# Second attention: rows stacked by transfers instead of selector matmuls, and a unit's value matmuls in one block

## What was changed

- The selector matmuls, their copies on ScalarE, the four masked copies of keys on GpSimd and the selector matrix's load go. Instead SyncE issues 12 transfers for the keys and 12 for the queries of each unit, each of 8 rows of 512 floats, from the compact tensors to the stacked ones. The constant rows are filled once on GpSimd ahead of the first unit.
- A third and a fourth buffer of exponentials are added. The 16 value matmuls of a unit, four blocks before, now stand one after another at turn 1, behind the score tile 1 and the transposes of the maxima, one stage later than the exponentials.
- The projections of the next batch's queries and keys all stand at turn 13 of three stages. The expert weights' loads 1 to 3 of the second layer wait for the end of the attention, since a buffer of exponentials lies in their place.

```diff
+        STACKED = 3 * R * 16
...
+            def stack_keys(u):
+                b, g = u // NG, u % NG
...
+                for r in range(R):
+                    for n, part in enumerate((kc_hi, kc_lo, kc_hi)):
+                        row = 32 * r + n * HD
+                        sp.dma_start(km[u % 4][row:row + HD, r, :].bitcast(f32), part[g * HD:(g + 1) * HD, :].bitcast(f32)).then_inc(b_kd, 16)
+
+            def stack_queries(u):
...
+                if u >= 2:
+                    sp.wait_ge(b_qm, u - 1)
...
+                for r in range(R):
+                    for n, part in enumerate((qc_hi, qc_hi, qc_lo)):
+                        row, at = 32 * r + n * HD, g % 4 * 32 + r * HD
+                        sp.dma_start(qs[u % 2][row:row + HD, :].bitcast(f32), part[at:at + HD, g // 4, :].bitcast(f32)).then_inc(b_qd, 16)
+
+            for u in range(B * NG):
+                stack_keys(u)
+                stack_queries(u)
...
-            def key_copies(b, g):
-                pool.wait_ge(b_ks, b * NG + (g + 1))
-                for r in range(R):
-                    ins = nc.gpsimd.tensor_tensor(km[g % 4][:, r, :], ks, head_rows[:, r:r + 1].broadcast_to([P, S]),
-                                                  ALU.mult)
-                ins.then_inc(b_km, 1)
...
-            def stack_q(g):
-                nc.tensor.matmul(psum[:, 0, :], selq[:, 0, g % 4, :], qc_hi[:, g % NG // 4, :], start=True, stop=False)
-                nc.tensor.matmul(psum[:, 0, :], selq[:, 1, g % 4, :], qc_lo[:, g % NG // 4, :],
-                                 start=False, stop=True).then_inc(b_sq, 1)
...
-            def values(b, g, t):
...
+            def values(b, g, h):
+
+                pe.wait_ge(b_ex, b * (2 * NQ) + (g * 2 * QT + 4 * h + 4))
...
+                for t in (2 * h, 2 * h + 1):
+                    for r in range(R):
+                        ins = nc.tensor.matmul(psum[32 * r:32 * r + 32, 7, :], va[:, t, g % NG, :], pt[t][:, r, :],
+                                               start=(t == 0), stop=(t == QT - 1), tile_position=(0, 32 * r))
...
                         if front:
-                            pe.wait_ge(b_km, b * NG + (s + 1))
+                            pe.wait_ge(b_kd, b * (NG * STACKED) + (s + 1) * STACKED)
+                            pe.wait_ge(b_qd, b * (NG * STACKED) + (s + 1) * STACKED)
                     if front:
                         scores(b, s, i)
-                    if i in (0, 2) and s >= 2:
-                        values(b, s - 2, QT - 2 + i // 2)
...
                         maxima_t(b, s - 1)
+                    if i == 1 and s >= 2:
+                        values(b, s - 2, 0)
+                        values(b, s - 2, 1)
...
-                        if i in VALUED:
-                            values(b, s - 1, VALUED.index(i))
```

More of the change, by code:

```diff
@@ L33 @@
 AW1 = KH * (H + 2 * NG * HD) + KH * H + KH * (E1 + 1)
-NSELQ = 2 * 4 * P
-NSELK = 2 * NG * P
 NJ = T // P
@@ L41, with program @@
 BF = 6 + 3 + 2 * E1 + 2 * H
-def program(nc, x_in, aw0_in, aw1_in, sel_in, ws0_in, moe0_in, moe1_in, pad_in, const_in, bias_in, out):
+def program(nc, x_in, aw0_in, aw1_in, ws0_in, moe0_in, moe1_in, pad_in, const_in, bias_in, out):
     f32, f32r = mybir.dt.float32, mybir.dt.float32r
@@ L84, in program @@
         xn = [place(f"xn{l}", c, [P, TT, HX]) for l, c in enumerate((xn0, xn1))]
-        awr = [place("aw0", aw0, [P, 2 * AW0], f32r), place("aw1", aw1, [P, 2 * AW1 + NSELQ + NSELK], f32r)]
-        raw0, raw_sel = place("raw0", stg0, [P, AW0]), place("raw_sel", on1, [P, NSELQ + NSELK])
+        awr = [place("aw0", aw0, [P, 2 * AW0], f32r), place("aw1", aw1, [P, 2 * AW1], f32r)]
+        raw0 = place("raw0", stg0, [P, AW0])
         raw1 = [place("raw1_a", buf0 + 7176, [P, AWA]), place("raw1_b", aw1 + 2 * AW1, [P, AW1 - AWA])]
@@ L132, in program @@
         ident = const[:, 0:P]
-        kone = const[:, P:P + 1]
         low = [const[:, P + 1:P + 1 + E0 * E0], const[:, P + 1 + E0 * E0:CF0 - R]]
-        head_rows = const[:, CF0 - R:CF0]
+        max_rows = const[:, CF0 - R:CF0]
         before, ones = const[:, CF0:CF0 + P], const[:, CF0 + P:CF0 + 2 * P]
@@ L173, in program @@
         (w0_hi, w0_lo), _ = attention_weights(0, AW0, 3 * H, E0)
-        (w1_hi, w1_lo), take = attention_weights(1, AW1, H + 2 * NG * HD, E1 + 1)
-        selq = take(2, 4, P)
-        selk = take(2, NG, P)
+        (w1_hi, w1_lo), _ = attention_weights(1, AW1, H + 2 * NG * HD, E1 + 1)
         work_r0, work_f0 = place("work_r0", work0, [P, 12288], f32r), place("work_f0", work0 + 12288, [P, 3088])
@@ L197, in program @@
         va = tf(QT, NG, 32)
-        pt = [tf(R, S) for _ in range(2)]
+        pt = [tf(R, S) for _ in range(2)] + [place(f"pt{n + 2}", c, [P, R, S]) for n, c in enumerate((aw1 + 2 * AW1 + 1024, xt1 + 8192))]
         ot = tf(S)
@@ L201, in program @@
         rec = tf(QT * R)
-        ks = tf(S)
         lt = [place("lt0", buf0 + 5088, [P, B, S]), work_f1[:, 1536:1536 + T].rearrange("p (b t) -> p b t", b=B)]
@@ L256, in program @@
         b_pj, b_kv, b_hi, b_lo, b_vt, b_va = (sem(n) for n in ("b_pj", "b_kv", "b_hi", "b_lo", "b_vt", "b_va"))
-        b_sq, b_qs, b_sk, b_ks, b_sn, b_mx = (sem(n) for n in ("b_sq", "b_qs", "b_sk", "b_ks", "b_sn", "b_mx"))
+        b_qd, b_kd, b_sn, b_mx = (sem(n) for n in ("b_qd", "b_kd", "b_sn", "b_mx"))
         b_m1, b_m2, b_mt, b_qm, b_st, b_ex = (sem(n) for n in ("b_m1", "b_m2", "b_mt", "b_qm", "b_st", "b_ex"))
@@ L284, in turns @@
         def turns(s, following):
-            if following and s == NG - 1:
-                return {"maxima": 1, "project": 4, "stack_k": 7, "stack_q": 10, "outputs": 14}
+            never = QT * R
             if s == NG + 1:
[L289 to L292, removed]
+                return {"maxima": 1, "project": never, "values": 4, "outputs": 14}
+            if following and NG - 3 <= s < NG:
+                return {"maxima": 1, "project": 13, "values": never, "outputs": 11}
+            return {"maxima": 1, "project": never, "values": never, "outputs": 14}
+        STACKED = 3 * R * 16
         @block.sync
@@ L346, in _ @@
                 load_results(0, b, 1)
-                if b == 1:
-                    sp.dma_start(raw_sel[:], sel_in).then_inc(s_raw, 16)
+            def stack_keys(u):
+                b, g = u // NG, u % NG
+                if g == 0:
+                    sp.wait_ge(b_lo, 3 * b + (2 if b else 1))
+                if u:
+                    sp.wait_ge(b_kd, u * STACKED)
+                if u < 4:
+                    sp.wait_ge(b_km, u + 3)
+                else:
+                    sp.wait_ge(b_st, 2 * QT * (u - 3))
+                for r in range(R):
[3 more added lines that the diff above has]
+            def stack_queries(u):
+                b, g = u // NG, u % NG
+                if g % 4 == 0:
+                    sp.wait_ge(b_lo, 3 * b + (3 if g else 1 if b else 2))
+                if u:
+                    sp.wait_ge(b_qd, u * STACKED)
+                if u >= 2:
+                    sp.wait_ge(b_qm, u - 1)
+                else:
+                    sp.wait_ge(b_km, u + 1)
+                for r in range(R):
[5 more added lines that the diff above has]
+                stack_queries(u)
             def load_weights(n):
-                if n == 0:
-                    sp.wait_ge(b_sq, B * NG)
-                    sp.wait_ge(b_sk, B * NG)
+                if n == 1:
+                    sp.wait_ge(b_pv, 2 * B * NG)
                 if n >= 4:
@@ L473, in _ @@
             root(1, B - 1)
-            def key_copies(b, g):
-                pool.wait_ge(b_ks, b * NG + (g + 1))
-                for r in range(R):
-                    ins = nc.gpsimd.tensor_tensor(km[g % 4][:, r, :], ks, head_rows[:, r:r + 1].broadcast_to([P, S]),
-                                                  ALU.mult)
-                ins.then_inc(b_km, 1)
+            for n in range(2):
+                nc.gpsimd.memset(qs[n].bitcast(u32), 0).then_inc(b_km, 1)
+            for n in range(4):
+                nc.gpsimd.tensor_tensor(km[n], zero[:, 0:1].unsqueeze(2).broadcast_to([P, R, S]),
+                                        max_rows.unsqueeze(2).broadcast_to([P, R, S]), ALU.add).then_inc(b_km, 1)
             def chunk(n):
@@ L489, in _ @@
                 for g in range(NG):
-                    key_copies(b, g)
                     if b == 0 and g == 1:
@@ L805, in scores_t @@
                 ins.then_inc(b_st, 1)
-            def values(b, g, t):
-                pe.wait_ge(b_ex, b * (2 * NQ) + ((g * QT + t) * 2 + 2))
-                if t == 0 and g >= 1:
+            def values(b, g, h):
+                pe.wait_ge(b_ex, b * (2 * NQ) + (g * 2 * QT + 4 * h + 4))
+                if h == 0 and g >= 1:
                     pe.wait_ge(b_ot, b * NG + g)
-                if t == 0 and g % NG == 0:
+                if h == 0 and g % NG == 0:
                     pe.wait_ge(b_va, b + (g // NG + 1))
-                for r in range(R):
```

(97 more changed lines are left out.)

## The computation

```python
q = q.reshape(Bx, Sx, N_GROUPS, R, HEAD_DIM).transpose(0, 2, 3, 1, 4)   # N_GROUPS 8, R 4, HEAD_DIM 8
k = k.reshape(Bx, Sx, N_GROUPS, HEAD_DIM).transpose(0, 2, 1, 3)
v = v.reshape(Bx, Sx, N_GROUPS, HEAD_DIM).transpose(0, 2, 1, 3)
sim = jnp.einsum('bgrsd,bgtd->bgrst', q, k) / math.sqrt(HEAD_DIM)
attn = jax.nn.softmax(sim, axis=-1)
out = jnp.einsum('bgrst,bgtd->bgrsd', attn, v)
```

## The kernel as it stood

| | |
|---|---|
| three runs | 1258.24, 1264.54, 1268.32 us (median 1264.54) |
| profiled execution | 1256.37 us, span 1254.4 us |
| TensorE busy | 1048.4 us (84%) |
| VectorE busy | 768.1 us (61%) |
| ScalarE busy | 626.8 us (50%) |
| GpSimd busy | 513.7 us (41%) |

### Its profile

How to read it: one execution, slowest core, us unless ns; L and a number is a source line. 1 busy time by engine, 2 the same in 40 slices (tenths; PEclk the granted TensorE clock), 3 DMA queues, 4 the chain that set the end, 5 groups by cost and what they waited for, 6 DMA issues and landing times.

```text
span 1254.4 us, 18666 instructions
## 1 busy us (share of the span) xinstructions
PE 1048.4 (84%) x5872; PEld 771.1 (61%) x5872; DVE 768.1 (61%) x1557; ACT 626.8 (50%) x960; POOL 513.7 (41%) x469
## 2 busy tenths in 40 slices
PE   4889443957899970489999999999999996799996
PEld 3777433846899960355555555555555546688885
DVE  5685112544555536578879887888788855244427
ACT  6215102546565541446666666676666664344431
POOL 3203763047645447252222344444453206343333
PEclk9999766988999995699999999999999998899999
DMA  6751222036444427000000000000000105233334
GB/s 238 300 256 52 97 89 71 0 97 201 144 132 128 132 89 318 0 1 1 1 1 1 14 26 25 28 25 25 25 26 14 51 1 168 82 105 102 102 123 197
DMA packets 41597, 109.37 MB, mean 87 GB/s; under 512 B 6232, under 2 KB 23384, under 8 KB 40856
## 3 DMA queue, kind: packets, MB, share of 16 engines
q1 hardware_dynamic: 28560, 71.79, 17.0%
q0 software_dynamic: 11808, 32.37, 7.0%
q10 hardware_dynamic: 1152, 4.19, 0.8%
HBM read 73.87 MB, written 52.42 MB: 101 GB/s over the span
## 4 chain that ended last, share of the span: by engine, by line
PE 69%; DVE 12%; another core or an unknown queue 5%; issue 4%; ACT 3%; POOL 3%; DMA 3%; SPq 0%; DVEq 0%; ACTq 0%; POOLq 0%
PE psum L794 11%; PE psum L815 10%; PE psum L803 9%; PE psum L511 4%; PE psum L513 4%; PE psum L512 4%; PE psum L597 4%; PE psum L598 4%; PE psum L599 4%; DVE work_f L1656 2%; PE psum L583 2%; PE psum L608 2%; DVE x L1508 2%; DMA yg<-yk 1%
## 5 line engine op out<-in xcount | busy, mean ns | idle before, releaser
L1656 DVE TENSOR_REDUCE work_f<-psum 128x1 f32<-128x512 f32 x512 | 348.0, 688 | 73.8 <-PE psum L794 70.3
L1177 ACT ACTIVATE work_f<-psum 128x1024 f32<-128x1024 f32 x256 | 251.8, 1026 | 60.4 <-PE psum L803 57.8
L478 POOL TENSOR_TENSOR work_r<-work_f,const 128x512 fp32r<-128x512 f32 x128 | 129.1, 1038 | 280.4 <-ACT work_f L1155 280.4
L794 PE MATMUL psum<-work_r 128*128 128x512 f32 x512 | 221.3, 439 | 10.1 <-DVE work_f L1656 6.1
L431 POOL DMA_INDIRECT yk<-yb,dest x134 | 128.7, 961 | 151.9 <-ACT yb L1034 120.2
L794 PEld LDWEIGHTS psum<-work_r 128*128 128x128 f32 x512 | 96.3, 189 | 141.8 <-DVE work_f L1656 114.0
L803 PE MATMUL psum<-work_r 128*128 128x512 f32 x512 | 163.1, 400 | 0.8 <-ACT work_f L1177 0.8
L815 PE MATMUL psum<-work_f 128*32 128x512 f32 x1024 | 136.7, 606 | 0.1
L424 POOL DMA_INDIRECT xg<-xn,slot x112 | 108.6, 970 | 31.8 <-issue 30.1
L597 PE MATMUL psum<-wexp,xbh 128*128 x268 | 104.1, 388 | 19.2 <-POOL wexp L500 12.3
L803 PEld LDWEIGHTS psum<-work_r 128*128 128x128 f32 x512 | 95.3, 190 | 23.6 <-ACT work_f L1177 5.7
(11 more groups left out here) (217 smaller groups left out, 2245.8 us busy)
## 6 DMA issues: line engine op xcount, KB each, us to landing
xb<-xg SPq DMA_DIRECT2D x67, 258.0 KB
xg<-in_pad SPq DMA_DIRECT2D x1, 10320.0 KB
yg<-yk SPq DMA_DIRECT2D x20, 512.0 KB, 9.6
stage<-in_moe SPq DMA_DIRECT2D x16, 608.0 KB, 4.1
xg<-in_pad SPq DMA_DIRECT2D x1, 7224.0 KB
stage<-in_moe SPq DMA_DIRECT2D x16, 384.0 KB, 3.6
yg<-yk ACTq DMA_DIRECT2D x8, 512.0 KB, 13.9
yk<-yb,dest POOLq DMA_INDIRECT x134
```

Of the source, the lines that this page charges most:

```text
L478: ins = nc.gpsimd.tensor_tensor(km[g % 4][:, r, :], ks, head_rows[:, r:r + 1].broadcast_to([P, S]), ALU.mult)
L794: nc.tensor.matmul(psum[:, 1 + i % 2, :], qs[g % 2][:, t * P:(t + 1) * P], km[g % 4][:, r, :], start=True, stop=True).then_inc(b_sn, 1)
L1177: nc.scalar.activation(pt[t % 2][:, 2 * h:2 * h + 2, :], psum[:, 3 + 2 * h:5 + 2 * h, :], ACT.Exp, scale=float(HD) ** -0.5).then_inc(b_ex, 1)
L1656: v.reduce_max(mx[:, s % 2, i:i + 1], psum[:, 1 + i % 2, :], AX.X).then_inc(b_mx, 1)
```

## Expected

The prediction took the TensorE-VectorE loop, with VectorE nearly full, as the bound: 1264.5 + 42 (units) + 6 (start) - 2 (selector load), a little less for the first batch, gives 1306 us, between 1280 and 1340 us.

## On the chip

The edit cost 9.5% of the run time.

The changed kernel takes 1383.17 us (median of 10 runs, 1377.80 to 1386.13) against 1262.85 us for the kernel before on the same chip. The ratio is 1.095, with a 95% interval from 1.0929 to 1.0972: slower, by 120 us. The prediction had the direction right and the size wrong: 1383 us lies above its range of 1280 to 1340 us.

The account below looks back on a forecast made before the run.

Parts of the forecast that it names:

- The loop between TensorE and VectorE sets the end: In the attention units, this loop sets the end with VectorE nearly full; a plain unit takes 14.07 us before the change.
- One block of 16 value matmuls costs VectorE a gap of 2.6 to 3.4 us instead of 1.69 us: At turn 1, VectorE idles until score tile 2; a unit grows 0.9 to 1.7 us, about +42 us over 32 units.
- The transfers take 12.5 us per unit, within 15.4 us: On SyncE's queue, 24 issues of 0.52 us each fit within a unit of about 15.4 us, with little to spare.
- The start, "about +6 us": Ahead of the first unit, 24 issues in a row replace two matmul pairs and copies, adding about 6 us.
- A little less for the first batch, where TensorE's clock is low: In the first batch, fewer matmuls help TensorE at its low clock; a little comes off the sum, no separate size given.
- Neither ScalarE's nor GpSimd's copies are on this loop; their removal gives little: In the attention units, the copies taken out are not on the TensorE-VectorE loop, so removing them gives little; no figure given.
- The other side, "about 1235 us if TensorE were the limit": Rival: TensorE limits every unit, so fewer matmuls and shape changes give about 1 us per unit; faster by over 1%: 0.07.

## Looking back

### Why the direction was right and the size was not

The measured outcome, 1262.85 to 1383.17 us, has three causes of similar size, and no single one. Taken back one after the other from the changed kernel: the token scatters that run in one row instead of three per unit, 49.0 us (1383.17 to 1334.18); half of the transfers (the rows of heads 1 and 3 of each group not stacked), 39.0 us (to 1295.17); the value matmuls in one block instead of four, 35.3 us (to 1259.83). The kernel before took 1265.52 us beside these runs, so the first of the three is open by about 3 us. The order matters for the last two: with all transfers in place the four blocks give only 15.8 us (1334.18 to 1318.41), and the transfers then 58.6 us (1318.41 to 1259.83), since a unit waits for the later of the two.

- **The loop between TensorE and VectorE sets the end: right of the kernel before, not of the changed one as it stands.** With four blocks, the scatters spread over the units again and half of the transfers left out, the gaps in a unit are 0.20, 0.73 and 0.74 us, as in the kernel before, and the kernel takes 1259.83 us. In the changed kernel SyncE's queue and the row of scatters came in between: the queue holds 21% of the chain that ended last, and 0% before.
- **One block of 16 value matmuls costs VectorE a gap of 2.6 to 3.4 us instead of 1.69 us: right.** The gap measures 2.96 us in the changed kernel. The unit grew less than forecast: a plain unit (one away from the turn of a batch) from 14.07 to 14.95 us where about 15.4 us was forecast, and a batch of 8 units from 119.9 to 128.6 us, 1.09 us per unit for 1.3. So the block costs 35.3 us, where 42 us was counted.
- **"The transfers take 12.5 us per unit, within 15.4 us": the term was mis-sized, and it changed the limit.** The 0.52 us per issue came from transfers of 512 KB; one of 8 rows of 2 KB takes 0.66 us. With the gaps in the queue 24 of them take 16.12 us, above the 14.95 us of a plain unit with one block. So the queue sets the pace of plain units: the first score matmuls of two stood 16.11 us apart, each released by a transfer. Over a batch the margin is thin, 129.0 us of the queue against 128.6 us of the engines, and the two together take 132.9 us, since they are late in different units. The Trainium skill's page "DMA: Bandwidth & Descriptors" (section "Issuing engines are not separate DMA queues") calls the sequencer's time to initiate a DMA "usually small relative to the DMA itself". That compares it with a single DMA; here 24 such times of 0.66 us stand one behind another in each unit, and their sum is what counts.
- **The start, "about +6 us": mis-sized.** The first score matmul came 19 us later (550.28 against 531.15 us), for two reasons of about the same size. The first compact keys came 9.8 us later, behind the fills of the constant rows on GpSimd (last section), which the prediction put at nothing. From these keys to the first score matmul it took 18.3 us instead of 9.0: the 24 issues take 8.06 + 7.96 us there.
- **"A little less for the first batch, where TensorE's clock is low": misread.** In the kernel before the granted clock is 0.95 from 533 to 565 us and 1.00 from 565 to 660 us, the upper of its two levels (2.4 GHz) nearly throughout, so the few microseconds taken off the sum for it have no row behind them.
- **"Neither ScalarE's nor GpSimd's copies are on this loop; their removal gives little": the step that failed.** It asked what the copies cost and not what they held back. GpSimd's masked copies waited for each unit's keys, and so paced the token scatters behind them in the same list. Without them GpSimd issued all 48 in 66 us, and the other engines nearly stood still. A wait for each unit's transfers in the list, and nothing else, gave 49.0 us back. With the row of scatters started some 135 us later the stall moved with it and the kernel took 1384.81 us, so it is the row of scatters and not the place in the program. Its price could have been read ahead: in the first layer of the kernel before 64 scatters stand in one row, and from 120 to 180 us, within that row, VectorE is busy for 9.3 us, after 43.2 us in the 60 us ahead of it.
- **The other side, "about 1235 us if TensorE were the limit": no run shows it.** The matmuls and copies that went gave about 9 us between the first score matmul and the last transposes (490.3 against 499.1 us), in the run with four blocks, spread scatters and half of the transfers left out, and its first score matmul came 9.9 us later (541.02 against 531.15 us).

With the scatters spread again and nothing else changed the kernel takes 1334.18 us, inside the forecast range. That would have been luck: 39.0 us of it come with half of the transfers, and the sum had the transfers only at the start, with about 6 us.

What stays open is what the engines lack during a row of scatters. Most of their idle times end with no releaser that the profile shows. It is not the stacking transfers beside the scatters, since the row in the first layer has none and stalls too. In the stretch from 733 to 792 us the scatters' queue filled 26.3% of the DMA engines' time, so on average they are not full. The instruction queues moved 3 packets in this stretch, 1 in 60 us of the row that was started later (870 to 930 us), and 5 in the kernel before from 733 to 792 us. That fits engines short of instructions, but engines that stand still also need fewer, so it is not shown.

### What to carry to other kernels

An instruction taken out of an engine's list takes its wait out too: look at what stood behind it, put the wait back if that work must be spread, and look in the trace of before for a place where the same work already runs unspread. Price many small transfers by their issue time on the queue, from rows of small transfers, and compare the sum with the period of the loop, for plain units and for a whole round of them. Where two buffers couple two engines, a block of matmuls longer than the work that the buffers hold leaves the other engine idle for the rest: 2.96 us here.

### What the runs showed of the hardware

Small VectorE instructions waited for GpSimd. GpSimd's four fills (128x2048, 14.27 us in all, 3.57 us each) ran beside VectorE's instructions on 128x4 elements, which take 0.16 to 0.19 us just before (515.67 to 516.27 us). The timeline of the changed kernel ahead of the first unit:

```profile
517.56 14.27 POOL L504 TENSOR_TENSOR work_r<-zero,const 128x2048 fp32r<-128x2048 f32 x4
...
521.21 3.52 DVE L1246 TENSOR_TENSOR rs<-rs 128x4 f32<-128x4 f32 x1
...
524.77 3.53 DVE L1247 TENSOR_SCALAR rs<-rs 128x4 f32<-128x4 f32 x1
...
528.33 3.52 DVE L1248 TENSOR_TENSOR rs<-rs 128x4 f32<-128x4 f32 x1
531.88 0.16 DVE L1249 SCALAR_TENSOR_TENSOR rs<-mv,rs 128x4 f32<-128x4 f32 x1
531.96 0.68 DVE L1585 TENSOR_TENSOR work_r<-work_f,work_r 128x512 fp32r<-128x512 f32 x1
```

Each of the three lasts as long as one fill, and the first compact keys (L1585) come at 531.96 us, 9.8 us later than the same instruction in the kernel before (522.19 us). The Trainium skill's page "SBUF — State Buffer" (section "SBUF: two separate sides") says that VectorE and GpSimd share a pair of ports under an exclusive lock: a GpSimd instruction that reads SBUF and a VectorE instruction with two SBUF inputs, or in a two-port mode, block each other for the whole instruction. The trace agrees for the two instructions with two inputs (L1246 and L1248), with 3.52 us for 0.16 to 0.19; L1247 has one input, and whether it ran in such a mode the trace does not show.

The second surprise is the stall itself: 48 scatters, one each 1.27 us, with which TensorE, VectorE, ScalarE and SyncE's queue came almost to rest for some 50 us, while three scatters in a row per unit, in the run with the wait put back, left no such stretch. SyncE's twelve issues that take 7.96 us took 15.44 us there. In the three rows on record the first 7 to 10 us pass as usual: TensorE or ScalarE first idles for over 1 us without a visible cause at 731 us in the row from 723.9 us, at 865 us in the row from 858.9 us, and at 126 us in the first layer's row from 115.8 us.
